# One tile and one attention unit for all late tokens of a layer, and layer two's attention after all of its tiles

### What is the reference?

```python
h = tok(x, gamma, beta, W, b)                      # [16, 36, 192]
h = concat([cls, h], axis=1)                       # [16, 37, 192]
h = h + attn(layernorm(h), wq, wk, wv, wo)         # 12 heads of 16, rope, causal
xf = layernorm(h)
# ffn(xf):
combine = top2(softmax(xf @ Wg.T + bg))            # 8 experts, two kept
hw = (xf @ A + ba) * combine                       # rank 16
qkv = xf @ Wqkv.T + bqkv + 2 * (hw @ Bm + combine @ bb)
h = h + softmax(q @ k.T / 4) @ v @ Wproj.T + bproj # 12 heads, no mask
```

### What was edited?

A layer now has four main tiles and one late tile of 80 rows (all 16 images), and one late unit. The late tile is the last of its layer. In layer one the units run further behind the tiles than before. In layer two the five tiles run first, with what is left of layer one's attention in the first two steps; then come the four main units and the late unit of layer two, in an order written out for each engine. The scores of units 5 and 6 go to banks 5 and 6, those of the others to banks 0 and 1, so that two units' scores can lie in the memory of the matmul results at once. GpSimd makes the blocks of the late queries in place of VectorE, and ScalarE evacuates the late unit's output. The late values lie in a layout of 96 columns: the two products per main unit and tile half replace twelve with 32 columns. The second layer's values have a tile of their own. The constants grow by the masks for this.

```diff
 MAIN = 4
 SETS = 2
-TILES = MAIN + SETS
+TILES = MAIN + 1
+LATE = MAIN
 SLOT = 32
 PER = IMG // MAIN
 NMAIN = SLOT - 1
 LEFT = SEQ - SLOT
-NLEFT = IMG // SETS * LEFT
+NLEFT = IMG * LEFT
+COPIES = 6
...
-        TOKENS = [(0, 0), (0, 1), (0, 2), (0, 3), (0, 4), (0, 5), (1, 0), (1, 2), (1, 1), (1, 3), (1, 5), (1, 4)]
-        ATTEND = [(0, 0), (0, 1), (0, 3), (0, 4), (1, 0), (1, 1), (1, 3), (1, 4)]
-        STEP = [1, 2, 4, 5, 8, 9, 11, 12]
-        LEFT_ATTEND = [(0, 2), (0, 5), (1, 2), (1, 5)]
-        LEFT_STEP = [3, 6, 10, 12]
-        PROJECT = [(0, 0), (0, 1), (0, 2), (0, 3), (0, 4), (0, 5), (1, 0), (1, 1), (1, 2), (1, 3), (1, 5), (1, 4)]
-        STEPS = STEP[-1] + 2
-
-        def unit_at(n):
-
-            return STEP.index(n) if n in STEP else None
-
-        def left_at(n):
-
-            return LEFT_STEP.index(n) if n in LEFT_STEP else None
+        TOKENS = [(layer, t) for layer in range(2) for t in range(TILES)]
+        ATTEND = [(layer, t) for layer in range(2) for t in range(MAIN)]
+        NMAINS = len(ATTEND)
+        DRAIN = [0, 1, LATE, 2, 3]
+        PROJECT = TOKENS[:TILES] + [(1, t) for t in DRAIN]
+        LAST = NMAINS - 1
+        SCORE_BANK = [0, 0, 0, 0, 0, 5, 5, 0]
 
         def whole(t):
 
...
+        def score_of(m):
+
+            two = ps[:, SCORE_BANK[m]:SCORE_BANK[m] + 2].rearrange("p a n -> p (a n)")
+            return two.rearrange("p (c n) -> p c n", c=4)[:, 0:3, 0:PER * keys_of(m)]
+
+        def qk_bank(u):
+
+            return bank[1] if u in (6, 8) else bank[6]
 
...
+            def left_query_blocks(i):
+
+                pool.wait_ge(queries_t_out, TOKENS.index((i, LATE)) + 1)
+                if i:
+
+                    pool.wait_ge(left_scores_ready, 1)
+                own = cn[0:96, C_HEAD:C_HEAD + 6 * LEFT].rearrange("p (h r) -> p h r", h=6)
+                own = own.unsqueeze(1).to_broadcast([96, IMG, 6, LEFT])
+                for b in range(2):
+                    q = qTL[:, b].rearrange("p (j r) -> p j r", r=LEFT).unsqueeze(2).to_broadcast([96, IMG, 6, LEFT])
+                    to = qLbd[:, b, :, 0:6 * LEFT].rearrange("p j (h r) -> p j h r", h=6)
+                    last = nc.gpsimd.tensor_tensor(to, q, own, ALU.mult)
+                last.then_inc(left_queries, 1)
+
+            def mask_left_values(j):
+
+                pool.wait_ge(left_values_out, j + 1)
+                if j >= 2:
+
+                    pool.wait_ge(left_attended, 1)
+                tiles = slice(2 * (j % 2), 2 * (j % 2) + 2)
+                to, v = (x[:, tiles].rearrange("p t (b h d) -> p (t b) h d", b=2, d=HD) for x in (vlbd, vlr))
+                part = cn[:, C_PART:C_PART + COPIES].unsqueeze(1).unsqueeze(3).to_broadcast([P, 4, COPIES, HD])
+                nc.gpsimd.tensor_tensor(to, v, part, ALU.mult).then_inc(left_values_masked, 1)
...
+            add_bias(TILES)
+            root(TILES + 1)
+            left_query_blocks(0)
+            add_bias(TILES + 1)
+            root(TILES + 2)
+            mask_left_values(0)
+            mask_left_values(1)
+            add_bias(TILES + 2)
+            for u in range(TILES + 3, UNITS):
+                root(u)
+                add_bias(u)
+            left_query_blocks(1)
+            mask_left_values(2)
             mask_left_values(3)
 
 
...
+            left_v_evac(2)
+            left_v_evac(3)
+            exps(4)
+            exps(5)
+            pt_evac(4)
+            left_exps(1)
+            o_evac(4)
+            pt_evac(5)
+            exps(6)
+            o_evac(5)
+            left_pt_evac(1)
+            exps(7)
+            pt_evac(6)
+            left_o_evac(1)
+            o_evac(6)
+            pt_evac(7)
+            o_evac(7)
...
+            softmax_shift(4)
+            softmax_shift(5)
+            divide(4)
+            left_shift(1)
+            divide(5)
+            softmax_shift(6)
+            left_divide(1)
+            residual(1, 0)
+            divide(6)
+            softmax_shift(7)
+            residual(1, 1)
+            divide(7)
+            residual(1, LATE)
+            residual(1, 2)
+            pt_rest(7)
+            residual(1, 3)
...
+            def left_scores(layer):
+
+                pe.wait_ge(keys_t_out, TILES * (layer + 1))
+                pe.wait_ge(left_queries, layer + 1)
+                pe.wait_ge(scores_shifted, 5 if layer else 4)
+                to = left_score
                 if not layer:
                     pe.wait_ge(pool_filled, 5)
                     pe.matmul(to.rearrange("p (i k) -> p i k", k=SEQ), identb,
-                              maskl.unsqueeze(1).to_broadcast([P, PER, SEQ]), start=True, stop=True, skip_group_check=True)
-                for n in range(PER):
+                              maskl.unsqueeze(1).to_broadcast([P, EIGHT, SEQ]), start=True, stop=True, skip_group_check=True)
+                for n in range(EIGHT):
                     for e in range(2):
                         for b in range(2):
                             for half in range(2):
-                                g, j = 2 * b + half, PER * half + n
+                                g, j = 2 * b + half, EIGHT * half + n
                                 mm = pe.matmul(to[32 * g:32 * g + 32, n * SEQ:n * SEQ + SEQ],
-                                               qLbd[:, s, b, j, :], kT[:, 2 * e + b, 8 * s + j, :],
+                                               qLbd[:, b, j, :], kT[:, 2 * e + b, j, :],
                                                start=bool(layer) and e == 0, stop=(e == 1),
...
+                for g in range(3):
                     mm = pe.transpose(bank[2][:, g * P:g * P + P], prM[:, g, :], ident)
+                if ATTEND[m][0]:
+                    mm = pe.matmul(bank[2][:, 3 * P:3 * P + 2 * SLOT], prM[:, 3, :], cn[:, C_FOLD:C_FOLD + 2 * SLOT],
+                                   start=True, stop=True, skip_group_check=True)
                 mm.then_inc(probs_t, 1)
...
-                            s, c = (2 * b + e, 2) if r == 1 else (2 * b + r // 2, e)
-                            to = bank[3][32 * r:32 * r + 32, P * b:P * b + P]
-                            mm = pe.matmul(to, vs[:, at_t, h, :], pbd[:, c, s].rearrange("p i q -> p (i q)"),
-                                           start=(e == 0), stop=(e == 1 and not layer), tile_position=(0, 32 * r),
-                                           skip_group_check=True)
-                            if layer:
-                                mm = pe.matmul(to, vlbd[:, at_t, h, :], pbd[:, 3, s].rearrange("p i q -> p (i q)"),
-                                               start=False, stop=(e == 1), tile_position=(0, 32 * r),
-                                               skip_group_check=True)
+                            s = 8 + 2 * b + e if r == 1 else 4 * e + 2 * b + r // 2
+                            mm = pe.matmul(bank[3][32 * r:32 * r + 32, P * b:P * b + P], vs_of[layer][:, t, h, :],
+                                           pbd[:, s].rearrange("p i q -> p (i q)"), start=(e == 0),
+                                           stop=(e == 1 and not layer), tile_position=(0, 32 * r), skip_group_check=True)
+                    if layer:
+                        mm = pe.matmul(bank[3][0:96, P * b:P * b + P], vlbd[:, t, 96 * b:96 * b + 96],
+                                       pbd[:, 12 + b].rearrange("p i q -> p (i q)"), start=False, stop=True,
+                                       skip_group_check=True)
                 mm.then_inc(attended, 1)
...
+            qk_rotary(0)
+            values(0)
+            fill_gap(9, 3)
+            x_transpose(1)
+            fill_gap(12, 1)
+            qk_transpose(0)
+            fill_gap(13, 3)
+            qk_rotary(1)
+            values(1)
+            embed_token(2)
+            scores(0)
+            for n in range(2, TILES):
+                x_transpose(n)
+                qk_transpose(n - 1)
+                if n > 2:
+                    project(0, n - 3)
+                if n + 1 < TILES:
+                    embed_token(n + 1)
+                p_transpose(n - 2)
+                qk_rotary(n)
+                values(n)
+                scores(n - 1)
+                attend(n - 2)
+
+            x_transpose(TILES)
+            low_rank(TILES)
+            for n in range(TILES, UNITS):
+                ahead = n + 1 < UNITS
                 if n == TILES:
-                    qk_transpose(n - 1)
+                    qk_transpose(LATE)
+                    left_rows(0)
+                    project(0, 2)
                 if ahead:
                     x_transpose(n + 1)
-                if here:
-                    hw_transpose(n)
+                hw_transpose(n)
                 if n == TILES:
-                    project(*ATTEND[c])
-                if here:
-                    qk_direct(n)
-                if left_tile(n - 1):
-                    left_rows(n - 1)
+                    p_transpose(3)
+                    left_rows(1)
```

(64 more changed lines are left out.)

### Where does the old version spend its time?

The page is one execution under the profiler, slowest core; times in us unless marked ns, Lnnn a source line. Parts: engine busy times, 40 slices in busy tenths (PEclk is TensorE's granted clock), DMA queues, the critical chain, the costliest instruction groups (busy, mean ns, idle before and its releaser), DMA issues.

```text
span 170.9 us, 5533 instructions
## 1 busy us (share of the span) xinstructions
PE 147.0 (86%) x2269; PEld 124.1 (73%) x2269; DVE 115.1 (67%) x354; ACT 76.4 (45%) x205; POOL 43.7 (26%) x63
## 2 busy tenths in 40 slices
PE   7199999999998995898978697989868999897593
PEld 2069889766998894777966586887658988775491
DVE  2499999750276486869678887764889684289501
ACT  0969802100211304465563746564077774563520
POOL 8400780440260330335343404112212000100000
PEclk9969999999999999999999879999999999999969
DMA  5999910000000000000000000000000000000000
GB/s 174 355 401 435 428 40 0 0 6 0 0 4 0 0 4 0 6 0 4 0 6 0 6 4 0 0 4 4 0 4 4 4 23 5 25 11 4 23 4 30
DMA packets 3006, 8.62 MB, mean 50 GB/s; under 512 B 597, under 2 KB 1190, under 8 KB 2854
## 3 DMA queue, kind: packets, MB, share of 16 engines
q1 hardware_dynamic: 2838, 7.88, 12.0%
q10 hardware_dynamic: 144, 0.39, 0.7%
HBM read 7.82 MB, written 0.45 MB: 48 GB/s over the span
## 4 chain that ended last, share of the span: by engine, by line
PE 63%; DVE 13%; ACT 10%; issue 7%; DMA 4%; SPq 1%; POOL 0%; ACTq 0%; DVEq 0%
PE ps L1297 19%; PE ps L1716 5%; PE ps L1653 4%; DMA win<-in_tokw 4%; ACT xin L659 3%; PE ps L1379 3%; PE ps L1657 3%; PE ps L1280 2%; PE ps L1520 2%; PE ps L1699 2%; PE ps L1565 2%; PE ps L1685 2%; PE ps L1516 2%; PE ps L1616 1%; PE ps L1460 1%
## 5 line engine op out<-in xcount | busy, mean ns | idle before, releaser
L1297 PE MATMUL ps<-xh,ws 128*128 128x336 f32 (+2 forms) x144 | 29.3, 320 | 0.0
L1297 PEld LDWEIGHTS ps<-xh,ws 128*128 128x128 f32 x144 | 22.7, 193 | 2.6 <-issue 2.0
L1297 PE MATMUL ps<-xl,ws 128*128 128x336 f32 (+2 forms) x96 | 20.6, 308 | 0.0
L659 ACT ACTIVATE xin<-ps 32x384 f32<-32x384 f32 (+1 forms) x28 | 14.7, 526 | 7.8 <-PE ps L1616 7.2
L418 POOL TENSOR_TENSOR mv<-mv,cn 128x1 f32<-128x1 f32 x12 | 6.8, 568 | 39.1 <-DVE mv L926 39.1
L1297 PEld LDWEIGHTS ps<-xl,ws 128*128 128x128 f32 x96 | 15.7, 189 | 0.0
L1653 PE MATMUL ps<-xin,vs 128*32 128x128 f32 x192 | 12.9, 303 | 1.2 <-ACT xin L659 1.1
L1086 DVE TENSOR_TENSOR hid<-hid,ps 128x192 f32<-128x192 f32 (+1 forms) x12 | 4.2, 350 | 10.8 <-PE ps L1716 10.8
L1716 PE MATMUL ps<-lws,xsq 96*128 96x192 f32 (+1 forms) x48 | 10.3, 337 | 1.1 <-DVE hid L1086 0.5
L1653 PEld LDWEIGHTS ps<-xin,vs 128*32 128x32 f32 x192 | 8.3, 118 | 2.2 <-ACT xin L659 1.6
L451 POOL TENSOR_TENSOR xsq<-xin,cn 128x384 f32<-128x384 f32 x4 | 3.4, 840 | 23.9 <-ACT xin L605 23.9
(11 more groups left out here) (194 smaller groups left out, 402.2 us busy)
## 6 DMA issues: line engine op xcount, KB each, us to landing
lws<-in_lw SPq DMA_DIRECT2D x1, 2124.0 KB, 15.4
xin<-in_x SPq DMA_DIRECT2D x6, 338.0 KB, 7.2
win<-in_tokw SPq DMA_DIRECT2D x3, 576.0 KB, 8.8
win<-in_tokw SPq DMA_DIRECT2D x2, 384.0 KB, 8.7
cn<-in_con SPq DMA_DIRECT2D x1, 567.5 KB, 11.2
win<-in_tokw ACTq DMA_DIRECT2D x1, 384.0 KB, 3.4
out<-hid SPq DMA_DIRECT2D x4, 96.0 KB
out<-hid SPq DMA_DIRECT2D x2, 30.0 KB
```

Of the source, the lines that this page charges most:

```text
L659: e = nc.scalar.activation(pbd[own, 0:n, :, i, :], src[own, 0:n], ACT.Copy)
L1297: mm = pe.matmul(patches(bank[2 * ih + b0], a), stationary[part], moving(v[:, c], a, half, ih), start=opens, stop=closes, skip_group_check ...
```

### How long did it take before?

| what | before |
|---|---|
| median of 3 runs | 172.72 us (171.57 to 172.93) |
| the profiled execution's own time, and its span | 172.67 us, 170.9 us |
| PE busy | 147.0 us (86%), 2269 matmuls |
| DVE busy | 115.1 us (67%), 354 instructions |
| ACT busy | 76.4 us (45%), 205 instructions |
| POOL busy | 43.7 us (26%), 63 instructions |
| the chain that ended last | PE 63%, DVE 13%, ACT 10%, issue 7%, DMA 4% |

### What was predicted before the run?

The prediction took TensorE as nearly the limit where the change acts, and the order of waits as setting the pace after 160. Tiles to 131.5 plus an end of 28 gave 159.5, with 1.8 above the span 161 us, range 156 to 167.

### What happened to the run time?

New time over old: 1.0229, so slower.

The kernel after takes 176.75 us (median; 175.5 to 177.93) against 172.72 us before. The ratio is 1.0229, with a 95% interval of 1.0176 to 1.0282: slower by 2.3%, where 161 us had been forecast.

The account below looks back on a forecast made before the run.

Parts of the forecast that it names:

- Layer one ends near 92: Layer one's tiles: one step fewer, a step being 7.2 us, counted as minus 7 us, ending near 92.
- Layer two's tiles end at 131.5: Layer two: five tiles at about 6.3 us, 31.5, plus some 8 for leftover attention and doubled late unit: 39.5.
- The end takes 28 us instead of 19.4: Attention alone after the tiles: four main units, the late one and about 6 us latency, some 26; 28 with last write.
- Merged late value products save about 2 us of TensorE: Late value products: 96 calls of 290 ns become a sixth as many, about 2 us of TensorE, inside the steps.
- Query blocks on GpSimd relieve VectorE: Layer two's tile steps: four query blocks move to GpSimd, off VectorE; no size of its own given.
- The strongest way to lose: Tile steps stay near 8 us; the tail, serialised by three engines with falling clock, takes 39: 175 us; slower 0.04.

### Why was the prediction wrong?

The main cause is the attention of layer two run alone at the end. In the kernel before, with six tiles a layer, moving that attention behind the tiles and changing nothing else of weight took 190.8 us, 9.6% more. From the last tile's transposes to the end the kernel before needs 20.4 us, this variant 49.4 and the kernel after 43.6: 23.2 us more than before, where its tiles had won 19.3.

- **Layer one ends near 92: right.** The late tile's query transposes begin at 90.3, against 98.7 before: 8.3 us came off, where 7 were counted from a step of 7.2. Between like calls a step is 7.7 us.
- **Layer two's tiles end at 131.5: right, in part by luck.** The last transposes begin at 131.2. Five tiles and the leftover attention of layer one took 40.9 us, where 39.5 were counted; that and layer one's earlier end cancel. The parts were off as well: the last three steps took 5.1 us each and not 6.3 (115.98 to 131.20), and the first two, with the leftover, 25.6.
- **The end takes 28 us instead of 19.4: the step that failed.** It took 43.6. The forecast summed busy times of VectorE, about 3.5 us for each of four units (3.1 on ScalarE), and 6 us of latency for the first; that makes 20 of its 26, and the late unit's share isn't worked out. Four things were missing in it:
  - The clock. TensorE's granted clock was 0.56 from 140 to 145 and 0.61 from 160 to 175, so that a unit's value products took 3.4 us instead of 2.0 and a projection 1.6 instead of 0.9. With 52 useless matmuls put into the waits of the end, the kernel took 1.0013 of the time before instead of 1.0229. The clock thus cost about 2.1%, nearly all of the measured loss. Even so the end took 39.9 us, and the rest of the gain from the tiles went into that.
  - The start. From the last transposes to the first value product 11.9 us passed (131.20 to 143.09), not 6: TensorE worked through 4.0 us of its list first (late values and two units' scores), the second unit's shift stood ahead of the first unit's division on VectorE, and TensorE stood for 1.5 us between the first unit's transposes (138.66 to 140.15) where no wait that the profile shows held it. A stall of 1.0 us before that held up only the late scores.
  - The late unit. Its value products took 4.5 us where two smaller units took 2.4, and they stand ahead of unit 6 in TensorE's list. With the added matmuls in place and the wide products of the late unit left out, the kernel was 1.5 us shorter from there to the end.
  - The list of TensorE. Those 1.5 us came through whole, so with the waits filled this list sets the end there, and not only the evacuations that the sum was built on.

  The start accounts for 5.9 of the 15.6 us too much. Behind it, the added matmuls won 5.3 us and the wide products are worth 1.5; by this estimate, of parts from different runs, some 3 us stay open.
- **Merged late value products save about 2 us of TensorE: wrong.** The estimate named 96 calls and a mean of 290 ns, though the 2 us don't follow from them (their product is 28 us, and the row's busy time 7.9). That mean is the length of a call in a pipeline: the narrow calls follow each other within some 40 ns (48 in 2.0 us). A main unit takes 2.0 us either way at the full clock.
- **Query blocks on GpSimd relieve VectorE: wrong in this place.** GpSimd's two passes at the passage between the layers held up two short VectorE operations for 1.8 us, and TensorE waited. With the blocks back on VectorE the passage took 12.8 us instead of 16.0, and the kernel 1.0075 of the time before. The Trainium skill, "SBUF — State Buffer", section "Who interferes with whom", says that a VectorE instruction with two inputs in this memory contends with a GpSimd one that reads it. The 128x8 product that took 1.02 us beside GpSimd and 0.17 alone agrees.
- **The strongest way to lose was named nearly as it came** (an end of 39 us, serialised and with a falling clock, 175 us), but with a chance of 0.04 and tied to tile steps that stay near 8 us, which they didn't. Its price was in the profile before: there the stretch from 160 on, with attention alone, already showed a clock of 0.84 and TensorE busy for 6.26 of 11 us. The last 20.4 us hold the value products of two of layer two's four main units and of one of its two late ones; twice that, 41 us, is an estimate that comes near the 43.6. The mistake was to take this as a cost of the last microseconds, and not as the rate at which all of the moved attention would run.

What stays open: holding the clock up and taking the blocks off GpSimd together took 0.9989 of the time before, no clear gain over the first alone, though both savings stand in the trace. There the half clock came back at another place, behind layer one's late products; what decides where it falls wasn't settled.

### What carries over to other kernels?

Work that fills the waits of another stage is not worth its busy time when it is moved out: price it at the rate at which it runs alone, as the last stretch of the profile shows it, and at the clock granted there. Count small matmuls by the distance from one start to the next, not by their mean length, and look at what else runs beside an operation before handing it to GpSimd.

### What did the runs show of the hardware?

- TensorE's clock can fall while it is busy: in the kernel after it fell within the late unit's products of 20 columns, which came without a wait for 4 us (granted clock 1.00 until 157, 0.84 from 157 to 158, 0.50 behind that), and the next products, of 128 columns, ran at 1.2 instead of 2.4 GHz. Matmuls whose results nobody reads, put into the waits and between these products, kept it at 1.00 from 145 to 165 us. The Trainium skill, "TensorE: Matmul & The Clock Gate", Part 1, has the throttled state as the default, which activity releases. The trace agrees in that the clock came back under work: TensorE was busy from 143.09 on, and the granted clock was 0.50 until 147 and 1.00 from 148.
- TensorE can stand still in the middle of equal matmuls that wait for nothing. In the run with added matmuls TensorE stands for 2.5 us between the first and the second of six equal ones:

```profile
135.71 0.28 PE L1709 MATMUL ps<-idle 128*128 128x256 bf16 x1
138.47 1.16 PE L1709 MATMUL ps<-idle 128*128 128x256 bf16 x5 [2.48 <-issue]
```

  The kernel after has 1.5 us at the same place of its list, behind the same burst of 256 small matmuls for the scores of two units and the late unit, and 1.0 us within the burst. The traces point to instructions that arrive late: in the kernel after and in the four variants of it, both stalls end 1.2 to 1.5 us after a transfer of 16 KB on the queue that the profile calls "instruction" has landed (here the transfer lands at 137.04 and TensorE goes on at 138.47). In the kernel before a stall of 1.0 us, at 156.10, ends 1.4 us after such a landing. No run tested it.
- A wide product in place of six narrow ones saved nothing in the late unit: twelve narrow calls and two wide ones take 0.52 us a group (154.12 to 154.64), and 24 narrow ones in the kernel before 0.25 to 0.3 (1.2 us for 96). Whether the wide calls themselves cost this or the change between 32 and 96 columns, no run separates.
